# The last stream's weight products in halves, the last product with the adjacency in halves for all graphs, and new orders of work

### What is the reference?

```python
h = relu(layernorm(x));  x = x + heads(h, adj)          # tanh attention, 8 heads
h = relu(layernorm(x));  x = x + laplacian(h, adj)      # L @ (h @ W + b)
h = relu(layernorm(x));  x = x + attention(h, adj)      # softmax attention, elu
h = relu(layernorm(x))
h = relu(adj @ (h @ W1) + b1)
h = relu(adj @ (h @ W2) + b2)
x = x + adj @ (h @ W3) + b3
```

### Which lines change?

Four things are changed. Stream 3's products with W2 and W3 go in halves too, so its results of the first two convolutions are cut into hi and lo. Stream 2's conv3 goes in halves, so its adjacency and its support3 results are cut as well; support3_out is no longer a step. The table START has new numbers for almost every step, so that all engines have new orders. The functions are the same.

```diff
-    SUPPORT2_HALVES = (0, 1, 2)
-    SUPPORT3_HALVES = (0, 1, 2)
-    CONV3_HALVES = (0, 1, 3)
+    SUPPORT2_HALVES = (0, 1, 2, 3)
+    SUPPORT3_HALVES = (0, 1, 2, 3)
+    CONV3_HALVES = (0, 1, 2, 3)
...
-    heads_hi=(11.09,),
-    heads_lo=(11.8,),
+    heads_hi=(6.9,),
+    heads_lo=(11.64,),
...
-    mask_scores0=(14.85, 21.51, 26.83, 31.24),
+    mask_scores0=(14.58, 21.77, 25.83, 31.64),
...
-    relu0_lo=(None, 12.41, 13.55, 19.1),
-    project=(None, 14.47, 16.0, 22.17),
+    relu0_lo=(None, 13.59, 15.71, 21.18),
+    project=(None, 14.65, 16.45, 22.06),
...
-    conv1_hi=(57.23, 64.39, 73.73, None),
-    conv1_lo=(57.7, 65.3, 74.2, None),
-    support2=(58.44, 59.13, 66.29, 67.11, 75.22, 76.3, 70.49, 72.91),
+    conv1_hi=(57.28, 64.04, 73.27, 71.18),
+    conv1_lo=(57.73, 64.49, 73.73, 71.63),
+    support2=(59.32, 58.47, 65.24, 67.14, 74.57, 75.29, 73.13, 72.42),
...
-    conv2_hi=(63.26, 71.42, 80.15, None),
-    conv2_lo=(63.69, 72.13, 80.59, None),
-    support3=(64.44, 65.23, 73.46, 74.5, 82.7, 81.62, 79.11, 79.7),
-    support3_out=(None, None, None, None, 83.73, 82.66, None, None),
-    conv3=(75.94, 77.02, 80.58, 81.26, 84.22, 83.42, 82.34, 83.9),
-    residual3=(77.79, 78.13, 82.35, 82.01, 85.05, 84.24, 83.09, 84.61),
+    conv2_hi=(62.85, 72.23, 79.69, 77.72),
+    conv2_lo=(63.29, 72.66, 80.12, 78.16),
+    support3=(64.03, 66.32, 73.85, 76.79, 81.74, 81.02, 78.9, 79.58),
+    conv3=(70.52, 77.61, 80.3, 80.66, 84.02, 82.95, 82.46, 83.27),
+    residual3=(74.32, 80.73, 81.74, 82.08, 84.74, 83.88, 83.21, 84.22),
...
-    support3_hi=(67.59, 67.06, 79.03, 76.78, None, None, 80.34, 82.92),
-    support3_lo=(68.01, 71.82, 79.44, 79.75, None, None, 81.28, 83.43),
-    adjT_hi=(64.15, 74.37, None, 46.51),
-    adjT_lo=(68.46, 74.94, None, 76.33),
+    support3_hi=(67.13, 67.45, 77.57, 77.93, 82.78, 82.06, 79.9, 80.62),
+    support3_lo=(67.59, 70.78, 79.1, 78.77, 83.55, 82.48, 81.4, 81.07),
+    adjT_hi=(66.56, 78.19, 73.72, 56.72),
+    adjT_lo=(68.48, 78.68, 74.2, 76.34),
...
-                      conv2_out=conv_out(1, b2_sb), support3_out=support_out(1)),
+                      conv2_out=conv_out(1, b2_sb)),
```

More of the change, by code:

```diff
@@ L6 @@
 START = dict(
-    keep_warm=(6.05, 7.93, 9.79, 12.57),
-    heads_hi=(11.09,),
-    heads_lo=(11.8,),
[L10 to L35, removed]
-    mask_scores0=(14.85, 21.51, 26.83, 31.24),
@@ L37 @@
[L37 to L48, removed]
@@ L49 @@
-    transpose0=(None, 10.64, 11.95, 17.47),
-    relu0=(None, 11.6, 12.92, 18.47),
-    relu0_lo=(None, 12.41, 13.55, 19.1),
-    project=(None, 14.47, 16.0, 22.17),
[L53 to L88, removed]
@@ L89 @@
-    conv1=(54.72, 61.71, 71.15, 67.83),
-    conv1_out=(56.37, 63.44, 72.51, 69.27),
-    conv1_hi=(57.23, 64.39, 73.73, None),
-    conv1_lo=(57.7, 65.3, 74.2, None),
-    support2=(58.44, 59.13, 66.29, 67.11, 75.22, 76.3, 70.49, 72.91),
-    support2_out=(60.43, 60.17, 69.01, 68.15, 76.26, 77.34, 76.52, 74.1),
-    conv2=(60.87, 69.6, 78.16, 77.38),
-    conv2_out=(62.15, 70.47, 79.29, 78.14),
-    conv2_hi=(63.26, 71.42, 80.15, None),
-    conv2_lo=(63.69, 72.13, 80.59, None),
-    support3=(64.44, 65.23, 73.46, 74.5, 82.7, 81.62, 79.11, 79.7),
@@ L100 @@
-    support3_out=(None, None, None, None, 83.73, 82.66, None, None),
-    conv3=(75.94, 77.02, 80.58, 81.26, 84.22, 83.42, 82.34, 83.9),
-    residual3=(77.79, 78.13, 82.35, 82.01, 85.05, 84.24, 83.09, 84.61),
-    store=(177.79, 178.13, 182.35, 182.01, 185.05, 184.24, 183.09, 184.61),
+    keep_warm=(6.3, 8.18, 10.05, 12.22),
+    heads_hi=(6.9,),
+    heads_lo=(11.64,),
+    gcn_hi=(17.49,),
+    gcn_lo=(24.04, 26.41),
+    att_cols=(19.43,),
+    att_hi=(21.58,),
+    att_lo=(31.55, 34.22),
@@ new lines @@
+    conv1_w_hi=(22.11,),
+    conv1_w_lo=(35.53, 38.56),
+    conv2_w_hi=(41.48,),
+    conv2_w_lo=(44.55, 45.36),
+    conv3_w_hi=(36.74,),
+    conv3_w_lo=(37.87, 59.05),
+    bias_less_one=(34.91,),
+    stats0=(3.06, 5.02, 8.75, 9.3, 9.85, 10.17, 12.65, 12.96),
+    variance0=(3.51, 5.65, 9.2, 9.75, 10.71, 10.62, 14.48, 14.19),
+    scale0=(3.77, 5.91),
+    normalise0=(5.34, 6.77, 11.02, 11.33, 13.28, 12.33, 17.35, 17.99),
+    scale0p=(None, 10.01, 11.07, 14.74),
+    transpose0g=(5.8, 7.23),
@@ new lines @@
+    relu0g=(6.28, 7.72),
+    project0g=(7.4, 8.84),
+    project_out=(10.03, 16.78, 18.17, 25.58),
+    transform=(10.9, 17.85, 19.18, 26.75),
+    transform_out=(12.09, 19.05, 21.1, 28.04),
+    to_nodes=(12.74, 24.04, 28.17, 29.61),
+    nodes_out=(13.44, 25.11, 29.46, 30.88),
+    scores=(13.13, 19.73, 24.48, 28.69),
+    mask_scores0=(14.58, 21.77, 25.83, 31.64),
+    tanh0=(15.83, 23.12, 28.51, 33.66),
+    mask_scores1=(18.3, 22.9, 26.96, 29.98),
+    tanh1=(19.56, 24.16, 29.93, 31.36),
@@ new lines @@
+    attend=(21.04, 25.78, 31.05, 34.97),
+    attend_out=(22.62, 27.06, 32.3, 36.25),
+    back=(23.59, 27.71, 33.31, 37.63),
+    residual0=(24.42, 24.76, 28.55, 29.22, 35.01, 34.14, 38.47, 38.81),
+    degrees=(20.85, 16.5, 16.83, 17.66),
+    lap_a=(21.34, 23.03, 27.67, 24.72),
+    adj_mask=(17.15, 36.67, 14.28, 16.3),
+    lap_b=(25.72, 12.39, 22.35, 30.29),
+    lap_c=(30.98, 27.1, 28.74, 32.24),
+    transpose0=(None, 11.8, 14.1, 18.45),
+    relu0=(None, 12.66, 14.96, 20.51),
+    relu0_lo=(None, 13.59, 15.71, 21.18),
@@ new lines @@
+    project=(None, 14.65, 16.45, 22.06),
+    normalise1=(25.1, 28.09, 29.56, 33.21, 36.08, 34.6, 40.76, 39.78),
+    square1=(27.55, 32.79, 37.92, 35.52, 37.26, 41.09, 42.28, 40.69),
+    scale1=(29.31, 33.38, 39.26, 36.22, 40.05, 42.12, 48.81, 42.91),
+    transpose1=(25.51, 32.91, 33.09, 33.75, 36.48, 36.7, 46.29, 40.63),
+    relu1=(26.29, 33.4, 35.26, 35.0, 37.66, 38.68, 47.22, 42.02),
+    relu1_lo=(28.89, 33.81, 35.75, 37.25, 38.07, 41.07, 47.88, 42.44),
+    gcn=(30.15, 34.28, 39.09, 38.08, 39.79, 45.39, 50.1, 43.55),
@@ new lines @@
+    gcn_out=(31.25, 35.36, 40.37, 39.18, 41.79, 46.5, 51.18, 44.9),
+    laplacian=(31.9, 35.94, 41.18, 40.51, 42.33, 48.77, 51.83, 46.47),
+    residual1=(32.82, 36.86, 42.77, 41.4, 43.16, 49.9, 52.66, 47.49),
+    normalise2=(33.47, 37.59, 43.55, 42.18, 43.81, 50.41, 53.42, 48.61),
+    square2=(34.6, 40.29, 46.83, 43.03, 46.07, 50.81, 55.23, 49.03),
+    scale2=(37.08, 40.88, 47.63, 43.71, 46.74, 53.98, 55.83, 51.91),
+    transpose2=(33.97, 38.91, 44.46, 42.58, 44.23, 53.73, 53.9, 49.05),
+    relu2=(35.92, 39.45, 45.42, 43.43, 44.77, 54.7, 54.44, 49.79),
@@ new lines @@
+    relu2_lo=(36.34, 40.04, 47.16, 44.07, 45.66, 55.71, 54.85, 50.67),
+    wh=(36.92, 41.29, 48.05, 44.68, 47.01, 56.71, 55.99, 51.14),
+    wh_out=(38.32, 42.68, 49.43, 45.71, 48.37, 58.14, 57.03, 52.96),
+    spread=(38.85, 43.21, 49.96, 46.24, 49.44, 59.2, 57.56, 53.49),
+    z_out=(39.2, 43.83, 50.56, 46.58, 50.05, 60.58, 57.89, 54.19),
+    logits=(39.6, 44.4, 51.58, 46.98, 51.0, 61.04, 58.33, 54.59),
+    exp=(39.9, 45.04, 52.58, 47.48, 51.7, 61.47, 58.76, 55.63),
+    reciprocal=(41.02, 45.62, 53.37, 48.22, 52.23, 62.0, 59.69, 56.68),
@@ new lines @@
+    normalise_probs=(41.76, 46.38, 53.6, 48.45, 52.7, 62.5, 59.92, 56.92),
+    product=(43.0, 46.83, 54.12, 49.55, 53.15, 63.21, 60.46, 57.61),
+    elu_exp=(44.08, 47.87, 54.97, 50.3, 53.93, 64.38, 61.21, 58.5),
+    elu_relu=(44.58, 48.29, 55.39, 51.76, 56.36, 65.09, 61.63, 59.28),
+    residual2=(45.29, 48.91, 56.04, 52.27, 58.51, 65.54, 62.08, 59.74),
+    stats3=(45.99, 49.35, 56.73, 53.05, 58.96, 66.41, 62.53, 60.19),
+    variance3=(46.89, 49.81, 57.19, 54.35, 59.6, 66.86, 63.2, 60.64),
@@ new lines @@
+    scale3=(49.7, 50.76, 57.45, 54.77, 60.37, 67.42, 63.46, 61.43),
+    normalise3=(51.21, 52.08, 59.15, 57.39, 63.89, 68.56, 65.26, 62.58),
+    residual2_bias=(65.87, 69.18, 65.18, 75.66, 77.04, 69.86, 66.74, 74.97),
+    ah=(51.95, 52.74, 60.0, 58.04, 64.81, 69.29, 65.97, 63.33),
+    ah_out=(53.32, 53.58, 60.83, 59.9, 69.05, 70.05, 66.86, 64.64),
+    ah_lo=(53.74, 54.04, 61.25, 60.73, 69.47, 70.47, 67.28, 66.1),
+    conv1=(54.51, 61.72, 70.98, 67.85),
+    conv1_out=(56.01, 63.07, 72.02, 70.32),
@@ new lines @@
+    conv1_hi=(57.28, 64.04, 73.27, 71.18),
+    conv1_lo=(57.73, 64.49, 73.73, 71.63),
+    support2=(59.32, 58.47, 65.24, 67.14, 74.57, 75.29, 73.13, 72.42),
+    support2_out=(60.32, 59.64, 66.29, 68.17, 75.61, 76.33, 74.17, 73.45),
+    conv2=(60.76, 69.63, 77.97, 76.01),
+    conv2_out=(61.86, 71.03, 78.73, 76.77),
+    conv2_hi=(62.85, 72.23, 79.69, 77.72),
+    conv2_lo=(63.29, 72.66, 80.12, 78.16),
+    support3=(64.03, 66.32, 73.85, 76.79, 81.74, 81.02, 78.9, 79.58),
+    conv3=(70.52, 77.61, 80.3, 80.66, 84.02, 82.95, 82.46, 83.27),
@@ L104 @@
+    residual3=(74.32, 80.73, 81.74, 82.08, 84.74, 83.88, 83.21, 84.22),
+    store=(174.32, 180.73, 181.74, 182.08, 184.74, 183.88, 183.21, 184.22),
     load_x=(0, 2, 3.5, 5),
```

### What does the profiler show before the change?

The page is one execution under the profiler, slowest core; times in us unless marked ns, Lnnn a source line. Parts: engine busy times, 40 slices in busy tenths (PEclk is TensorE's granted clock), DMA queues, the critical chain, the costliest instruction groups (busy, mean ns, idle before and its releaser), DMA issues.

```text
span 90.2 us, 2322 instructions; the slowest of 8 cores (88.7 to 90.2 us)
## 1 busy us (share of the span) xinstructions
PE 83.6 (93%) x798; PEld 75.9 (84%) x798; DVE 69.0 (77%) x214; ACT 65.9 (73%) x180; POOL 54.7 (61%) x130
## 2 busy tenths in 40 slices
PE   5979389999999999999999989999999999999970
PEld 5969278987988877999899978979999999999940
DVE  0244679999968998999999999989999345237680
ACT  6011555399999999996998999999995974377210
POOL 3140574305999897788788869893870960794000
PEclk9999999999999999999999999999999999999999
DMA  1998999950000000000000000000000000003055
GB/s 48 111 232 238 270 272 230 329 184 13 0 7 4 0 11 4 0 0 7 0 0 0 0 0 0 4 0 7 0 0 0 0 11 0 0 0 116 1 176 172
DMA packets 6155, 5.52 MB, mean 61 GB/s; under 512 B 640, under 2 KB 5376, under 8 KB 6144
## 3 DMA queue, kind: packets, MB, share of 16 engines
q1 hardware_dynamic: 6144, 5.38, 22.8%
HBM read 4.33 MB, written 1.05 MB: 60 GB/s over the span
## 4 chain that ended last, share of the span: by engine, by line
PE 52%; DVE 29%; DMA 8%; issue 4%; SPq 2%; ACT 1%; DVEq 0%
PE bank L795 27%; PE score_ps L795 21%; DMA x_in<-x 8%; DVE hT_r_lo L677 4%; DVE scores_sb L692 4%; DVE xn L663 4%; DVE x_res L702 3%; DVE u L712 3%; DVE x_res L718 2%; PE bank L846 2%; DVE x_out L777 1%; ACT scores_sb L534 1%; PE bank L896 1%; DVE probs L727 1%; DVE stats L635 1%
## 5 line engine op out<-in xcount | busy, mean ns | idle before, releaser
L401 POOL TENSOR_TENSOR rstd<-rstd,minus_half 128x1 f32<-128x1 f32 x16 | 9.2, 573 | 1.3
L692 DVE TENSOR_TENSOR scores_sb<-score_ps,adjT 128x1024 f32<-128x1024 f32 x8 | 9.6, 1218 | 0.4 <-issue 0.3
L534 ACT ACTIVATE scores_sb<-scores_sb 128x1024 f32<-128x1024 f32 x8 | 8.3, 1060 | 2.2 <-DVE scores_sb L692 2.1
L630 DVE BATCH_NORM_STATS2 stats<-x_in 128x6 f32<-128x256 f32 x8 | 3.2, 419 | 6.1 <-DMA x_in<-x 6.1
L795 PE MATMUL score_ps<-zeros 128*128 128x128 f32 x36 | 6.7, 346 | 1.0 <-POOL zeros L359 1.0
L795 PEld LDWEIGHTS score_ps<-zeros 128*128 128x128 f32 x36 | 6.2, 259 | 1.0 <-POOL zeros L359 1.0
L500 ACT ACTIVATE squared<-xn 128x256 f32<-128x256 f32 x16 | 6.7, 419 | 0.2 <-DVE xn L663 0.2
L663 DVE TENSOR_SCALAR xn<-x_res,sums 128x256 f32<-128x256 f32 x16 | 5.6, 360 | 0.1
L458 POOL TENSOR_TENSOR x_res<-x_res,b_sb 128x256 f32<-128x256 f32 x8 | 5.6, 730 | 0.0
L412 POOL TENSOR_TENSOR rstd<-rstd,minus_half 128x1 f32<-128x1 f32 x8 | 5.0, 625 | 0.0
L575 ACT ACTIVATE hT<-bank,columns_sb 128x256 f32<-128x256 f32 x8 | 3.8, 472 | 1.6 <-PE bank L795 1.5
(11 more groups left out here) (199 smaller groups left out, 344.0 us busy)
## 6 DMA issues: line engine op xcount, KB each, us to landing
out_x<-x_out SPq DMA_DIRECT2D x8, 128.0 KB, 1.8
x_in<-x SPq DMA_DIRECT2D x3, 256.0 KB, 6.9
W_sb<-w_conv SPq DMA_DIRECT2D x3, 256.0 KB, 6.0
adjT<-adj_t SPq DMA_DIRECT2D x4, 128.0 KB, 6.5
adj_in<-adj SPq DMA_DIRECT2D x4, 128.0 KB, 5.7
x_in<-x SPq DMA_DIRECT2D x2, 128.0 KB, 3.0
Wp_sb<-w_heads SPq DMA_DIRECT2D x1, 256.0 KB, 4.9
Wg_sb<-w_gcn SPq DMA_DIRECT2D x1, 256.0 KB, 5.3
```

The source lines that it names most:

```text
L401: nc.gpsimd.tensor_tensor(inv_std, inv_std, minus_half[:, 0:1], ALU.pow).then_inc(s_rstd[l], 1)
L534: nc.scalar.activation(t, t, ACT.Tanh).then_inc(s_tanh[i], 1)
L692: nc.vector.tensor_tensor(scores_sb[s % SCORE_BUFFERS][:, part(i, HALF), :].rearrange("p r (c n) -> p (r c) n", n=PN), score_ps[:, part(i, ...
```

### What were the times without the change?

| | before |
|---|---|
| median of 3 runs | 91.35 us |
| the profiled execution | 92.01 us |
| its span, slowest core (5); all cores | 90.2 us; 88.7 to 90.2 us |
| busy: TensorE, VectorE, ScalarE, GpSimd | 83.6, 69.0, 65.9, 54.7 us |
| chain that ended last: TensorE, VectorE, DMA | 52%, 29%, 8% |
| rounding of a result to hi by ScalarE, 128x256 (L594) | 0.38 us |
| copy to hi by VectorE, 128x512 (L757) | 0.42 us |
| remainder of an adjacency by GpSimd (L451) | 0.74 us |
| score mask by VectorE, 128x1024 (L692) | 1.22 us |

### What was expected?

It took TensorE's work from about 53 us to bound the kernel until VectorE's last operations. Of 0.8 us saved, 0.3 was left, with nothing for the early orders: 91.05 us, range 90.6 to 91.55.

### Faster or slower?

Change in run time: +1.0%.

The changed kernel takes 92.35 us (median of 5 runs, 91.94 to 92.46) against 91.35 us before (5 runs, 91.05 to 91.36). The ratio is 1.0102, with a 95% interval of 1.0077 to 1.0127: it is about 0.9 us slower. The prediction was 91.05 us, and its range ended at 91.55.

The account below looks back on a forecast made before the run.

Parts of the forecast that it names:

- The new orders of the first 53 us: First 53 us: same work, handed over between VectorE and TensorE; counted as nothing, only widening the range.
- From about 53 us TensorE has no gap that matters: From about 53 us until the last products, the time goes by TensorE's work; busy 5.00 of 5.00 at 65 to 70.
- The way to the other side: First stage: a product waits for the remainder behind a 1.2 us score mask, delay carried to 53 us, up to 0.6 us.
- the prediction's slow case: First-stage delay of up to 0.6 us, half covered by the 0.3 gain: 91.65 us; chance of slower 0.25.
- In all 0.8 us of TensorE's work: Products in halves: weight products of two graphs in two layers save 0.62 us, two graphs' adjacency products 0.18.
- Of 0.8 us, 0.3 is left: Kernel's end: five VectorE operations back to back end at about 87.7 us, before at 87.99, leaving 0.3 of 0.8.
- the 0.5 that the prediction gave back: Kernel's end: the part of TensorE's 0.8 us saving not kept, as VectorE's last five operations run back to back.
- the other engines had room: Between 70 and 80 us: room for the added copies, roundings and remainders, such as 0.69 us remainders on VectorE.
- The likeliest case of 91.05 us: Whole kernel: 0.3 us gained at the end, nothing counted for early orders; faster by over 0.2% had chance 0.53.

### Why was the prediction wrong?

The main cause of the slowdown is the new order of the steps in the first 62 us, which the change brings along with the halves. With the old order put back for those steps, and all halves and the new order behind them kept, the kernel took 91.23 us beside 91.30 of the kernel before (ratio 0.9998). With the new order there and behind it the kernel before, with its orders and its fewer products in halves, it took 92.97 us (ratio 1.016). TensorE's waits between its steps show where it goes: from the scores of stream 0 to conv2 of stream 0 they sum to 3.0 us before (0.10 and 2.88) and 4.0 us after (0.32 and 3.66), by the medians of the 8 cores.

Point by point:

- "The new orders of the first 53 us do the same work, in which VectorE and TensorE hand over to each other; I count nothing for them". This step failed: it put a term at nothing that measured 1.0 us of waits. The work is the same, but its price is in hand-overs. From 20 to 60 us TensorE, VectorE and GpSimd are each over 80% busy (GpSimd 8.1 to 9.5 of each 10 us on core 1 before) and they hand results to each other, so a swap of two steps can make some waits longer and others shorter. I took "the same work" for "the same time", and only widened the range a little. At 62 us the changed kernel was 0.84 us late.
- "From about 53 us TensorE has no gap that matters": misread. The row given for it covers 65 to 70 us. Before the change TensorE's waits from 53 us to conv2 of stream 0 (62 us) sum to 0.85 us; only from there on are they small (0.14 us to the last product).
- The way to the other side was named rightly: the second stream pair's remainder stands behind a 1.2 us score mask. In the trace it costs the changed kernel one wait, seen here on core 1, TensorE and then VectorE:

```profile
15.49 0.28 PE L794 MATMUL bank<-hT_r_hi,Wp_r_lo 128*128 128x256 f32 x1
16.05 0.36 PE L794 MATMUL bank<-hT_r_hi,Wp_r_hi 128*128 128x256 f32 x1 [0.28 <-DVE hT_r_lo L668]
```

```profile
14.12 1.19 DVE L691 TENSOR_TENSOR scores_sb<-score_ps,adjT 128x1024 f32<-128x1024 f32 x1
15.23 0.68 DVE L668 SCALAR_TENSOR_TENSOR hT_r_lo<-bank,hT_r_hi 128x512 fp32r<-128x512 f32 x1
```

  0.56 us pass between two matmuls that stand 0.12 apart elsewhere; by the median of the cores the wait is 0.34. Before the change this remainder is done ahead of the mask (core 1, VectorE):

```profile
13.42 0.68 DVE L669 SCALAR_TENSOR_TENSOR hT_r_lo<-bank,hT_r_hi 128x512 fp32r<-128x512 f32 x1
...
14.84 1.23 DVE L692 TENSOR_TENSOR scores_sb<-score_ps,adjT 128x1024 f32<-128x1024 f32 x1 [0.19 <-PE score_ps L795]
```

  With the old order of the steps numbered under 20.9 alone put back, the kernel took 91.71 us beside 91.04, a ratio of 1.0072 instead of 1.0102. So this mechanism, with all else of the front, is about a third of the loss (0.28 of the 1.0 us of waits; the intervals of the two ratios overlap). As a price for the whole early order it was too small: the prediction's slow case was 91.65 us, and the kernel took 92.35.
- The other two thirds come from the orders of the steps numbered 20.9 to 61.5: with the old order put back up to 20.9 the ratio is 1.0072, and up to 61.5 it is 0.9998. There is no single step. In the changed kernel waits of 0.35 to 0.42 us stand at 43, 48, 52 and 55 us, and before there are others of 0.2 to 0.46 at 43, 52 and 60. Most of the difference, 0.6 of 0.8 us, comes between 45 and 62 us. With the new order under 42.4 and the kernel before from there on, the kernel took 92.62 us (ratio 1.0133), but 0.55 us of its waits come from two steps that were moved to join the two tables. Putting GpSimd's weight remainders early removed the one at 48 us and others grew: 92.42 us, no gain.
- "In all 0.8 us of TensorE's work" is saved: right. The sum of its steps up to the last product fell by 0.75 us.
- "Of 0.8 us, 0.3 is left": mis-sized. From 62 us to the last residual the changed kernel gains 0.08 us. At the end the waits grew by 0.49 us (0.55 against 0.06), very nearly the 0.5 that the prediction gave back. The largest of them, 0.27 us just ahead of the last product, has the cause that it named, the remainder of graph 4 behind the residual of graph 6. But between 62 and 80 us, where it said that the other engines had room, another 0.17 us of waits came. The kernel with the old order put back up to 61.5 says the same: it saves the work and has 0.86 us more waits behind 62 us, and its time is that of the kernel before.
- The likeliest case of 91.05 us rested on the two wrong entries, 0 for the early orders and 0.3 for the late gain. The range ended at 91.55 us, below even its own slow case of 91.65.

One theory of mine fell, and it shows a trap. VectorE's tensor_scalars that met large GpSimd operations took up to 0.79 us instead of 0.34. Over the kernel that is an excess of 1.83 us against 0.43 before, more than the whole loss. With the old order of the steps under 20.9 put back, two of them happened to be pulled apart: the excess fell by 0.8 us, and TensorE's waits from 16 to 62 us by only 0.06 us (3.66 to 3.60). VectorE then waited for TensorE instead. Two smaller meetings at 48 and 50 us were gone in the run with GpSimd's weight remainders early, and TensorE's waits at 52 and 55 us stayed (0.48 and 0.40 us there, 0.42 and 0.36 in the changed kernel).

What stays open is which swaps of the steps numbered 20.9 to 61.5 cost the time. The runs narrow it to that stretch and speak against GpSimd's weights and the collisions as the main cause, but name no step.

### What carries over to other kernels?

A change that brings a re-ordering of statically ordered engines is two changes. Price the order by itself, or take the gain of the rest as unknown: here the halves, with the orders that came with them behind 62 us, were worth nothing measurable, and the early order cost 1.0 to 1.6%. Where several engines are over 80% busy, look at sums of waits between steps over a whole stretch, and don't credit the removal of one wait or of one slow operation: two such removals here (0.35 us and 0.8 us) gave nothing and 0.06 us.

At the end of a kernel, cutting a product into halves puts a rounding and a subtraction in front of it. Here the last product saved 0.09 us and waited 0.27, as no other product was left to fill the time.

### What did the runs show of the hardware?

A tensor_scalar of VectorE between two SBUF tiles of 128x256 float32 takes 0.34 to 0.35 us alone. Beside a GpSimd tensor_tensor of 128x256 it lasts until that is over: started at 28.01 beside one from 28.04 to 28.65, it ended at 28.80. Beside a GpSimd operation on one column (27.97 to 28.27, with the old order put back for the steps numbered under 20.9) it kept its 0.34 us. The Trainium skill, page SBUF — State Buffer, section "Who interferes with whom", calls the pair of SBUF ports that VectorE and GpSimd share an exclusive lock, and counts tensor_scalar among the operations that can take it. The trace agrees that one is held for the whole operation of the other. The same section says that a VectorE operation with both inputs in SBUF meets GpSimd's reads; in the changed kernel the residual of graph 1 (both inputs in SBUF) takes 0.65 us at 49.8 us beside a GpSimd product of probabilities, and 0.41 us elsewhere.

The granted TensorE clock is 0.99 to 1.00 on all cores before and after, so the 2.4 GHz level throughout, and plays no part in the difference.
